# Weight preparation for the second layer moved to earlier turns of the first, with four matmuls of constants in the third turn

**Trace summary.** The page is one execution under the profiler, slowest core; times in us unless marked ns, Lnnn a source line. Parts: engine busy times, 40 slices in busy tenths (PEclk is TensorE's granted clock), DMA queues, the critical chain, the costliest instruction groups (busy, mean ns, idle before and its releaser), DMA issues.

```text
span 296.4 us, 6480 instructions
## 1 busy us (share of the span) xinstructions
PE 256.4 (87%) x2137; PEld 201.0 (68%) x2137; DVE 214.9 (72%) x626; ACT 197.6 (67%) x581; POOL 164.5 (55%) x175
## 2 busy tenths in 40 slices
PE   7889998799878796689999999999999967578990
PEld 3555766666655495568888888888887754455990
DVE  3753788998965578988898989898888339964230
ACT  4046788778693736778888888888888724612750
POOL 0525564766811344866667776667775326307774
PEclk9976999999999999999999999999999995998997
DMA  7995000000000000000000000000000020201243
GB/s 229 373 445 250 3 21 0 3 0 2 4 0 0 2 0 0 1 2 3 0 2 0 4 2 0 0 2 2 2 3 0 2 68 5 77 0 40 46 37 29
DMA packets 6993, 12.33 MB, mean 42 GB/s; under 512 B 688, under 2 KB 5424, under 8 KB 6576
## 3 DMA queue, kind: packets, MB, share of 16 engines
q1 hardware_dynamic: 5552, 10.82, 9.8%
q0 software_dynamic: 1408, 1.08, 2.8%
HBM read 10.17 MB, written 1.74 MB: 40 GB/s over the span
## 4 chain that ended last, share of the span: by engine, by line
PE 57%; DVE 19%; issue 9%; POOL 8%; ACT 4%; DMA 1%; POOLq 1%; SPq 0%; DVEq 0%; ACTq 0%
PE high L600 6%; PE pair L568 6%; PE low L589 6%; PE high L556 5%; PE high L576 4%; PE high L383 3%; DVE hits L1126 3%; POOL out L1533 3%; DVE neg_max L809 3%; POOL xg L1527 3%; ACT prob L1221 2%; PE pair L372 2%; PE low L529 2%; PE low L530 2%; PE low L531 2%
## 5 line engine op out<-in xcount | busy, mean ns | idle before, releaser
L1498 POOL TENSOR_TENSOR head_rstd<-head_var,minus_half 128x8 f32<-128x8 f32 x32 | 52.4, 1636 | 19.8 <-DVE head_var L1008 19.8
L1504 POOL TENSOR_TENSOR prob<-prob,rinv 128x512 f32<-128x512 f32 x32 | 33.3, 1041 | 26.5 <-DVE rinv L1033 26.5
L1319 ACT ACTIVATE prob<-pair,neg_max 128x128 f32<-128x128 f32 x128 | 36.3, 373 | 2.0 <-DVE neg_max L997 1.8
L1221 ACT ACTIVATE prob<-pair,neg_max 128x128 f32<-128x128 f32 x88 | 25.0, 388 | 9.2 <-DVE neg_max L809 9.1
L997 DVE TENSOR_REDUCE neg_max<-pair 128x4 f32<-128x512 f32 x32 | 22.1, 691 | 12.0 <-PE pair L568 12.0
L556 PE MATMUL high<-const_sb,qkn 128*128 128x128 f32 x128 | 19.7, 277 | 6.1 <-DVE qkn L1014 4.9
L1311 ACT ACTIVATE qkT<-high,q_bias,q_gain 128x256 f32<-128x256 f32 x32 | 18.0, 564 | 8.9 <-DVE qkT L1021 8.7
L1027 DVE TENSOR_REDUCE rsum<-prob 128x4 f32<-128x512 f32 x32 | 21.7, 678 | 2.2 <-ACT prob L1319 2.2
L568 PE MATMUL pair<-qkT 64*128 64x128 f32 x256 | 22.9, 297 | 0.4 <-ACT prob L1319 0.3
L1002 DVE TENSOR_REDUCE sumsq<-sq 128x8 f32<-128x512 f32 x32 | 21.6, 676 | 2.0 <-ACT sq L1299 2.0
L1333 ACT ACTIVATE oT<-low 128x256 f32<-128x256 f32 x32 | 12.3, 385 | 15.7 <-PE low L589 15.6
(11 more groups left out here) (266 smaller groups left out, 732.3 us busy)
## 6 DMA issues: line engine op xcount, KB each, us to landing
fc1s_sb<-in_fc1s SPq DMA_DIRECT2D x1, 2048.0 KB, 14.1
fc2s_sb<-in_fc2s SPq DMA_DIRECT2D x1, 2048.0 KB, 18.5
wqk_sb<-in_wqk SPq DMA_DIRECT2D x1, 1024.0 KB, 8.2
tokens<-zx SPq DMA_DIRECT2D x1, 544.0 KB, 3.4
const_sb<-in_consts SPq DMA_DIRECT2D x1, 520.5 KB, 5.9
x_sb<-in_x SPq DMA_DIRECT2D x1, 512.0 KB, 4.7
fc_w_sb<-in_fc_w SPq DMA_DIRECT2D x2, 256.0 KB, 6.3
wv_sb<-in_wv SPq DMA_DIRECT2D x1, 512.0 KB, 9.0
```

Of the source, the lines that this page charges most:

```text
L1221: ex = act.activation(prob[:, i, r * L:(r + 1) * L], s_ps(b, i)[:, r * L:(r + 1) * L], ACT.Exp, bias=neg_max[:, i, r:r + 1])
L1319: ex = act.activation(prob[:, g, (2 * i + a) * L:(2 * i + a + 1) * L], s1_ps[a][:, i * L:(i + 1) * L], ACT.Exp, bias=neg_max[:, g, 2 * a + ...
L1498: pool.tensor_tensor(head_rstd[:], head_var[:], minus_half[:], ALU.pow).then_inc(hrstd_done, 1)
L1504: pool.tensor_tensor(p, p, bc(rinv[:, g, :], [P, HG, L], 2), ALU.mult).then_inc(normed1, 1)
```

**Old kernel.**

- time, three runs: 297.26 us median (295.84 to 297.5)
- profiled execution: 298.2 us, span 296.4 us
- busy: PE, DVE, ACT, GpSimd (POOL): 87%, 72%, 67%, 55% of the span
- column sums, L862 and L864, four times: 0.68 + 0.17 us of DVE, the first at 42.6 us, the last at 67.8 us
- high part of the value weights, L1279, once: 1.08 us of ACT at 43.6 us
- low part of the value weights, L915, once: 1.22 us of DVE at 51.6 us
- `warm` matmuls ahead of layer 0 (L322): six in 2.74 us at 1.48 us
- q/k weights: DMA issued, time to landing: 6.34 us, 8.2 us
- value weights: DMA issued, time to landing: 6.81 us, 9.0 us
- output weights of layer 1: DMA issued, time to landing: 7.29 us, 9.8 us
- transposes of k (L362) of turns 2 to 8 on the chain: at 22.49, 32.73, 40.31, 48.89, 57.92, 65.99, 74.06 us

**Task.**

```python
# layer 0 (16 heads of 8)
ada = silu(cond) @ ada_w.T + ada_b                       # g1, g2, s1, s2, sh1, sh2
h = _ln(x) * (1 + s1) + sh1
q, k, v = split(h @ qkv_w.T + qkv_b); q, k = rope(q), rope(k)
x = x + (softmax(q k^T / sqrt(8)) v @ proj_w.T + proj_b) * g1
x = x + (gelu((_ln(x) * (1 + s2) + sh2) @ fc1_w.T + fc1_b) @ fc2_w.T + fc2_b) * g2
# layer 1 (16 heads of 64)
h = _ln(x, ln1_g, ln1_b) + silu(t) @ W_ada.T + b_ada
qkv = (h @ Wqkv.T).reshape(b, n, 3, H, HD)
q = _ln(qkv[:, :, 0], qn_g, qn_b); k = _ln(qkv[:, :, 1], kn_g, kn_b); v = qkv[:, :, 2]
x = x + softmax(q k^T / sqrt(64)) v @ Wout.T
# then a top-k mixture of 8 experts over all tokens
```

**Change tried.** The column sums go to the end of DVE's turns 1 to 4, the high part of the value weights to the end of ACT's turn 1, and the low part to the end of DVE's turn 2. Each waits for its own weights alone, with two new semaphores; PE waits for the output weights of layer 1 ahead of its first use of them. GpSimd's `centre` (turns 5 to 8) and `split` (turns 6 to 9) stay where they are. In PE's turn 2, the third counted from zero, two `warm` matmuls are put ahead of the first softmax transposes and two more between the transpose of q and that of k.

```diff
@@ -222,6 +222,7 @@
         bw, yw = sb("bw", [2, C]), sb("yw", [E, C])
 
         s_x, s_cols, s_ada_w, s_w_ada = sem("x_loaded"), sem("cols_loaded"), sem("ada_w_loaded"), sem("w_ada_loaded")
+        s_wqk, s_wv = sem("wqk_loaded"), sem("wv_loaded")
         s_l0, s_l1, s_moe = sem("l0_loaded"), sem("l1_loaded"), sem("moe_loaded")
         silu_done, ada_ready, mod_done, gates_ready, gates_done = sem("silu_done"), sem("ada_ready"), sem("mod_done"), sem("gates_ready"), sem("gates_done")
         consts_set, stat_link, var_done, rstd_done = sem("consts_set"), sem("stat_link"), sem("var_done"), sem("rstd_done")
@@ -295,8 +296,8 @@
             sp.dma_start(proj_w[:], t["proj_w"]).then_inc(s_l0, 16)
             sp.dma_start(fc1_w[:], t["fc1_w"]).then_inc(s_l0, 16)
             sp.dma_start(fc2_w[:], t["fc2_w"]).then_inc(s_l0, 16)
-            sp.dma_start(wqk[:], t["wqk"]).then_inc(s_l1, 16)
-            sp.dma_start(wv[:], t["wv"]).then_inc(s_l1, 16)
+            sp.dma_start(wqk[:], t["wqk"]).then_inc(s_wqk, 16)
+            sp.dma_start(wv[:], t["wv"]).then_inc(s_wv, 16)
             sp.dma_start(wout[:], t["wout"]).then_inc(s_l1, 16)
             sp.dma_start(fc1s[:], t["fc1s"]).then_inc(s_moe, 16)
             sp.dma_start(fc2s[:], t["fc2s"]).then_inc(s_moe, 16)
@@ -442,10 +443,14 @@
                     scores(t - 2, 1)
                 if real(t - 3):
                     values(t - 3)
+                if t == 2:
+                    warm(5, 2)
                 if real(t - 2):
                     probsT(t - 2, 0)
                 if real(t - 1):
                     qT(t - 1)
+                    if t == 2:
+                        warm(5, 2)
                     kT(t - 1)
                 if t == B + 1:
                     z4T(0)
@@ -593,6 +598,8 @@
             def proj1(b, g):
 
                 pe.wait_ge(oT1_done, NG * b + g + 1)
+                if b == 0 and g == 0:
+                    pe.wait_ge(s_l1, 16)
                 if g == 0:
                     wait(pe, res1_done, b)
                     pe.wait_ge(h1T_done, min(b + 4, B))
@@ -857,7 +864,7 @@
             def weight_means(g):
 
                 if g == 0:
-                    dve.wait_ge(s_l1, 48)
+                    dve.wait_ge(s_wqk, 16)
                 heads = slice(g * 2 * HG, (g + 1) * 2 * HG)
                 dve.reduce_sum(wsum[:, heads], wqk[:, g, :].rearrange("p (h d) -> p h d", d=HD1), AX).then_inc(wsum_done, 1)
                 dve.wait_ge(wsum_done, 2 * g + 1)
@@ -908,9 +915,9 @@
                 if real(t - 3):
                     output_scales(t - 3)
                     outputs(t - 3)
-                if 4 <= t < 4 + NG:
-                    weight_means(t - 4)
-                if t == 5:
+                if 1 <= t < 1 + NG:
+                    weight_means(t - 1)
+                if t == 2:
                     dve.wait_ge(wv_split, 1)
                     dve.tensor_tensor(wv_lo[:], wv[:], wv_hi[:].bitcast(F32), ALU.subtract).then_inc(wv_split, 1)
 
@@ -1274,8 +1281,8 @@
 
             for t in range(B + 2):
                 turn0(t)
-                if t == 4:
-                    act.wait_ge(s_l1, 48)
+                if t == 1:
+                    act.wait_ge(s_wv, 16)
                     act.activation(wv_hi[:], wv[:], ACT.Copy).then_inc(wv_split, 1)
 
             evac_pT(B - 1, 2)
```

**After the run.** New time over old: 1.0108, so slower.

The changed kernel is slower: 298.95 us median (297.87 to 303.74, 19 runs) against 297.5 us before (294.48 to 301.47, 19 runs). The ratio of after to before, taken over the undisturbed runs of both (16 and 12 of 19; runs over 1.5% above the fastest of their kernel are left out), is 1.0108, 95% interval 1.0084 to 1.0133, while the medians of all runs are 0.5% apart. The profiled executions stand closer together than that: they took 298.85 and 298.2 us, with spans of 296.9 and 296.4 us.

What follows compares the result with a forecast made beforehand. Layer 0's turns were taken as paced by PE and DVE, turns 4 and 5 also by weight preparation on ACT and DVE; 2.1 - 0.3 - 0.4 (warm matmuls' delay) + 2.0 = 3.4 us gave 293.9 us, 8 in 10 between 291.8 and 296.6.

Steps and rivals of the forecast that it cites:

- a pair of sums takes 0.85 us, and with the low part 2.07 us: DVE's moved weight work, priced to land in idle time of nearly its size ahead of the first row maxima.
- charged with only 0.3 us: Cost allowed for turns 1 to 3, where the moved sums and value-weight split were expected to fit mostly into idle time.
- The idle time of 2.00 us: DVE's idle time ahead of turn 3's first row maximum in the kernel before; 0.77 us ahead of turn 2's.
- the clock's gain from 3 to 2 us: PE gains some 3 us at full clock; turn 3's row maximum cannot start before 26.2 us, so about 2 reach the end.
- the gain of 2.0 us: Warm matmuls fill PE's idle time in turn 2 and keep its clock up from 24 us; 6 chances in 10.
- The gain in turns 4 to 7: Layer 0 with weight preparation moved earlier: 0.5 us in turn 4, 1.4 in turn 5, 0.2 in turns 6 and 7.
- 1.9 us were forecast for these: Gains of 0.5 us in turn 4 and 1.4 us in turn 5, from moving the sums and value-weight split earlier.
- Another 0.2 us: Gain from moving the sums out of turns 6 and 7, where they run beside a chain that is PE's.
- The strongest way to the other side: Clock falls at 24 us anyway, late weights hold DVE and ACT in turn 1, PE paces later turns: 298.8 us.

**Why the prediction was wrong.**

The forecast was 293.9 us, 3.4 us faster; the kernel was slower, 298.95 us against 297.5 us, by a ratio of 1.0108.

- **Main cause.** DVE became late with turn 3's first row maximum, by 2.55 us. The change put a sum of columns, its scaling and the low part of the value weights between DVE's last work of turn 2 and the first row maximum of turn 3. They took 0.68 + 1.83 + 1.21 = 3.72 us in an idle stretch of 0.96 us (read from the kernel that leaves turn 2 free, with PE at full clock). The row maximum began 4.19 us after the start of turn 2's last save of the gates instead of 1.64 us, and the exponentials and PE's next scores followed. With this work taken out of turn 2 (the sums in turns 1, 3, 4 and 5, the low part in turn 6) and all else of the change kept, the ratio to the kernel before fell from 1.0108 to 0.9980 (0.9941 to 1.0018): 294.62 us, beside 295.98 us for the kernel before; the distance from turn 2's q/k evacuation to turn 3's fell from 10.27 to 7.50 us, and from turn 3's to turn 4's from 10.32 to 7.47 us.
- **Failed step: "a pair of sums takes 0.85 us, and with the low part 2.07 us", to fit in 2.00 us.** This was how turns 1 to 3 came to be charged with only 0.3 us. In the changed kernel both numbers were others. The work took 3.72 us: DVE's scaling of a 128x8 tile stood 1.83 us instead of 0.17 us, until GpSimd's product of 128x1024 (23.15 to 25.50 us) was over. With that product moved to the next turn the scaling took 0.17 us and the work 2.07 us, as priced, and the kernel took 296.95 us, a ratio of 1.0013 (0.9961 to 1.0065) in place of 1.0108. The idle time of 2.00 us had been read while PE ran its scores at half clock; once the constants had raised the clock, 0.96 us of it were left. The forecast did see that DVE and not PE would then set the start of the row maximum (26.2 us, 2.8 us behind the start of the gates' save at 23.44 us) and cut the clock's gain from 3 to 2 us for it; measured were 4.19 us.
- **The trace before showed the hold already.** DVE's normalisation has the same form of instruction; it took 0.34 us where it had begun ahead of GpSimd's next instruction and 0.56 us where GpSimd was already at work, ending at 30.56 us, when GpSimd's addition ended (30.48 us). Timeline of the kernel before:

```profile
17.84 0.34 DVE L789 TENSOR_SCALAR z<-x_sb,mv,rstd 128x128 f32<-128x128 f32 x1
...
29.76 0.72 POOL L1428 TENSOR_TENSOR roped<-rope_a,rope_b 128x256 f32<-128x256 f32 x1
30.00 0.56 DVE L789 TENSOR_SCALAR z<-x_sb,mv,rstd 128x128 f32<-128x128 f32 x1
```

  The Trainium skill, SBUF — State Buffer, section Who interferes with whom, says that DVE's scalar operations between SBUF tiles can use a port pair shared with GpSimd, and that whichever starts second blocks for the other's whole instruction. The trace agrees: GpSimd started at 23.15 us, DVE at 23.70 us, and both ended at 25.5 us.
- **Second failed step, the clock: kept up at 24 us, but without the gain of 2.0 us.** It was forecast that four matmuls of constants would keep the clock up from 24 us on and that 2 us of this would reach the end. The granted clock was 1.00 there in place of 0.50, and also in three of the five other kernels with these constants; in the other two PE had been at half clock since about 16 us and stayed there until 25 us, through the constants. But PE, faster now, stood idle for 2.88 us waiting for the late row maximum, and after that ran at half clock for 6.6 us, up to 35 us, in work that bounds the kernel: from turn 3's q/k evacuation to turn 4's 10.32 us, against 7.47 us with turn 2 free. Filling the gap with twelve matmuls kept the clock at 1.00 there and the stretch at 7.64 us, yet that kernel took 299.05 us, no less (ratio 1.0094). The constants alone, on the kernel before, changed nothing that can be measured (ratio 0.9999, 0.9968 to 1.0030), so the 2.0 us are not there even without the weight work.
- **What stays open.** The changed kernel without its constants, with the row maximum as late, had a ratio of 1.0024 (0.9970 to 1.0077), though its median, 298.32 us, is only 0.6 us under the changed kernel's. Neither half of the change is measurably slower alone, and both together are: the late row maximum is shown to be needed for the loss, but how much of it comes only through the constants, and how much of it in the average run is clock, is not shown.
- **Even without the loss the gain was missing.** With the product moved, or with turn 2 left free, the kernel was level with the one before (1.0013 and 0.9980, both intervals hold 1.0); the 3.4 us were not reached by any kernel.
- **The gain in turns 4 to 7, forecast 2.1 us, was 1.15 us.** It is all in the distance from turn 5's q/k evacuation to turn 6's, 9.22 us before and 8.07 us after, which holds ACT's high part, a pair of sums and the low part; 1.9 us were forecast for these. Another 0.2 us were forecast for the sums of turns 6 and 7, and the distances there stayed within 0.03 us (8.05 and 8.08, 8.08 and 8.07 us). The pieces of the chain of waits (0.33 us and 0.81 us of the split) overstated the split: with it alone put back, only 0.32 us of the 1.15 us were lost.
- **Turn 1 was priced about rightly.** The sums there and the value weights, which land just when ACT asks for them, were charged with a part of 0.3 us. The kernel that keeps both and leaves turn 2 free went from turn 1 to 2 in 6.50 us, against 6.71 us before, and those 0.21 us are the product of q, k and v, 1.12 us before, where the clock fell to half behind 16 us, and 0.91 us at full clock. In the changed kernel the weights landed 0.3 us later than in that one, ACT began the high part at 16.41 us instead of 16.10 us, and turn 2 got to its save of the gates 0.45 us later.
- **The strongest way to the other side** was taken to be weights landing late and a clock that falls anyway, with 298.8 us. The number was close, the way was another: in the profile the clock did not fall at 24 us but at 28 us, and the landing weights, though on the chain of waits, cost about half a microsecond.

**What to carry to other kernels.**

Work moved into idle time of DVE must be priced with what GpSimd does at that moment: an operation of 0.17 us became one of 1.83 us beside a 2.35 us product. Idle time that was read at PE's half clock is not there any more once the clock is up; do not count both the faster clock and the wide gap. Preparation that is needed much later belongs in a turn where its engine does not release the next step of the pipeline: the same sums and split, with turn 2 left free, took the changed kernel from 1.1% slower than before to no slower (0.9980, 0.9941 to 1.0018). Idle time filled to keep PE's clock up is worth only what the runs then give back: here four matmuls of constants gave a full clock in the profile and nothing in the median of ten runs.

**What the runs showed of the hardware that was not expected.**

- A DVE scaling of eight columns was held for 1.66 us by a GpSimd instruction that had started before it, in all four profiles in which the two met in turn 2 (1.83, 1.82, 1.83 and 1.83 us), and took 0.17 us where no GpSimd instruction was ahead of it. A DVE sum over 128x512 that ran while the same product began kept its 0.68 us.
- The half clock comes at different places in executions whose PE instructions are the same up to there: from about 16 us on in five of the eight profiles, and not in the other three, with PE idle for 1.6 to 2.0 us between 12 and 16 us in all eight. The Trainium skill, TensorE: Matmul & The Clock Gate, Part 1, says that the number of slow matmuls of one kernel varies from run to run with the phase of the activity monitor at the kernel's start. The profiles agree in that the place varies; no run here shows that phase. One profile per kernel is therefore not enough to price the clock; the median of the kernel before alone lay between 295.98 and 297.5 us from one set of runs to the next.
